# Dequantization product moved from GpSimd to VectorE, and start-up work redistributed among the projections

## The diff under test

The product of codes and scales becomes a step of its own ("product") on VectorE. Token units 0 and 1 are normalized and transposed within the unpacking, each with its own statistics, and units 2 and 3 among the projections, which now spread over 26 entries instead of 24. Three of the five blocks of `w_attn` are split within the unpacking and two (1 and 3) among the projections, with waits for as many as each projection needs; the fold of the value bias (`fold_rows`, `fold_bias`, `bias`) and the second loads of the input (`load_x`) move there as well. The numbers of feed-forward pieces issued by each block of the unpacking change a little. The core of the diff:

```diff
+SPLIT = (0, 2, 4, 1, 3)
...
-PIECES_UNPACK = (0, 0, 0, 3, 7, 11, 14, 18, 22, 25, 29, 33)
+PIECES_UNPACK = (0, 0, 2, 5, 8, 12, 15, 18, 22, 25, 29, 33)
...
-    steps += [("ln_load", 0, 0), ("codes", 0), ("codes", 1), *(("ln_load", 0, u) for u in range(1, NU)), ("codes", 2)]
-    roots = [("ln_root", 0, 1, r) for r in range(ROOT_STEPS)]
-    between = {1: norm_steps(0, 0), 4: [("ln_moments", 0, 1)], 5: [("ln_moments", 0, 2)], 6: [("ln_moments", 0, 3)],
-               7: roots[:6], 8: roots[6:], 9: [("ln_apply", 0, 1)], 10: [("ln_apply", 0, 2)],
-               11: [("ln_apply", 0, 3)]}
+    steps += [("ln_load", 0, 0), ("codes", 0), ("product", 0), ("codes", 1), ("product", 1),
+              *(("ln_load", 0, u) for u in range(1, NU))]
+    between = {0: norm_steps(0, 0), 1: [("ln_turn", 0, 0)], 6: norm_steps(0, 1)[:7], 7: norm_steps(0, 1)[7:],
+               8: [("ln_turn", 0, 1)]}
     for k in range(NC):
         ffn_until((PIECES_UNPACK[k - 1] + PIECES_UNPACK[k]) // 2 if k else 0)
         steps.append(("unpack", 2 * k))
         if k:
             steps.append(("unpack_rest", 2 * k - 1))
-        if 3 <= k + 1 < NC - 1:
+        steps += between.get(k, [])
+        if k + 2 < NC:
             steps.append(("codes", k + 2))
-        steps += between.get(k, [])
-        if k == 4:
-            steps.append(("fold_rows", 0))
-        elif 5 <= k < 10:
-            steps.append(("split_attn", k - 5))
+        if 8 <= k < 11:
+            steps.append(("split_attn", SPLIT[k - 8]))
         if 3 <= k < 11:
             steps.append(("ones", k - 3))
         ffn_until(PIECES_UNPACK[k])
         steps += [("unpack", 2 * k + 1), ("unpack_rest", 2 * k)]
-        if k == 1:
-            steps.append(("codes", 3))
-        elif k == 2:
-            steps.append(("ln_turn", 0, 0))
-        elif k == 7:
-            steps += [("fold_bias", 0), ("load_x", 0), ("load_x", NU)]
-        elif k >= 9:
-            if k < 11:
-                steps.append(("ln_turn", 0, k - 8))
-            if k == 9:
-                steps += [("bias", 0), ("bias", 1)]
-    steps += [("unpack_rest", 2 * NC - 1), ("ln_turn", 0, NU - 1)]
-    entries = [[] for _ in range(24)]
-    entries[0] += [("load_x", u) for u in range(1, NU)]
-    for n in range(4):
-        qk_steps(entries, 4 * n, 0, n)
+        if k + 2 < NC:
+            steps.append(("product", k + 2))
+    steps.append(("unpack_rest", 2 * NC - 1))
+    entries = [[] for _ in range(26)]
+    for n, at in enumerate((0, 4, 12, 16)):
+        qk_steps(entries, at, 0, n)
     for j in range(TT):
-        entries[2 + 2 * j].append(("v", 0, j))
+        entries[(2, 4, 6, 8, 14, 16, 18, 20)[j]].append(("v", 0, j))
     entries[15].append(("stage_half", 0))
+    others = [("ln_moments", 0, 2), ("ln_moments", 0, 3), *(("ln_root", 0, 2, r) for r in range(ROOT_STEPS)),
+              ("ln_apply", 0, 2), ("ln_apply", 0, 3), ("ln_turn", 0, 2), ("ln_turn", 0, 3)]
+    for n, step in enumerate(others):
+        entries[n // 2].append(step)
+    entries[11].append(("split_attn", SPLIT[3]))
+    entries[13].append(("split_attn", SPLIT[4]))
+    entries[10] += [("fold_rows", 0), *(("load_x", u) for u in range(NU + 1))]
+    entries[15].append(("fold_bias", 0))
+    entries[17] += [("bias", 0), ("bias", 1)]
     entries[-1] += [("stage_half", 1), ("stage", 0, 1)]
...
-            if b == 0 and u:
-                return stats0, mv0, rs0, 2 * (u - 1)
+            if b == 0 and u >= 2:
+                return stats0, mv0, rs0, 2 * (u - 2)
...
+                    if b == 0 and g == 1:
+                        sp.wait_ge(wa_lo, 5)
...
-                if s[0] == "codes":
-                    k = s[1]
-                    c = UNPACK[k]
-                    pool.wait_ge(sc_loaded[c // 4], 16)
-                    pool.wait_ge(codes_ready, k + 1)
-                    wait(pool, wt_full, 2 * k - 2)
-                    which, first = (c // 4, (c % 4) * 32) if c < 8 else (2, ((c - 8) // 2) * 64 + (c % 2) * 32)
-                    scale = SC[:, which, first:first + 32].unsqueeze(2).to_broadcast([P, 32, BLK])
-                    nc.gpsimd.tensor_tensor(WF[:, k % 2, :].rearrange("p (b w) -> p b w", w=BLK),
-                                            CODE[:, k % 2, :].bitcast(fp8).rearrange("p (b w) -> p b w", w=BLK),
-                                            scale, ALU.mult).then_inc(wf_ready, 1)
-                elif s[0] == "qk_third":
+                if s[0] == "qk_third":
...
-                    if k >= 2:
-                        dve.wait_ge(wf_ready, k - 1)
+                    wait(dve, wf_ready, k - 1)
...
+                elif s[0] == "product":
+                    k = s[1]
+                    c = UNPACK[k]
+                    dve.wait_ge(sc_loaded[c // 4], 16)
+                    dve.wait_ge(codes_ready, k + 1)
+                    wait(dve, wt_full, 2 * k - 2)
+                    which, first = (c // 4, (c % 4) * 32) if c < 8 else (2, ((c - 8) // 2) * 64 + (c % 2) * 32)
+                    scale = SC[:, which, first:first + 32].unsqueeze(2).to_broadcast([P, 32, BLK])
+                    nc.vector.tensor_tensor(WF[:, k % 2, :].rearrange("p (b w) -> p b w", w=BLK),
+                                            CODE[:, k % 2, :].bitcast(fp8).rearrange("p (b w) -> p b w", w=BLK),
+                                            scale, ALU.mult).then_inc(wf_ready, 1)
...
                         if b == 0:
-                            pe.wait_ge(wa_lo, 5)
+                            pe.wait_ge(wa_lo, 2 if s[2] < 4 else 5)
...
-                            pe.wait_ge(wa_lo, 5)
+                            pe.wait_ge(wa_lo, 3)
```

More of the change, by code:

```diff
@@ L335, in build @@
         flat = OP[:].rearrange("p k t -> p (k t)")
-        stats0 = flat[:, 0:36].rearrange("p (t s) -> p t s", s=6)
-        mv0 = flat[:, 36:48].rearrange("p (t s) -> p t s", s=2)
-        rs0 = flat[:, 48:60].rearrange("p (r t) -> p r t", r=2)
+        stats0 = flat[:, 0:24].rearrange("p (t s) -> p t s", s=6)
+        mv0 = flat[:, 24:32].rearrange("p (t s) -> p t s", s=2)
+        rs0 = flat[:, 32:40].rearrange("p (r t) -> p r t", r=2)
         MINUS = xT[:, 1, KT - 1, S - UNIT:].rearrange("p (n c) -> p n c", n=2)
@@ L749, in _ @@
                                             ALU.bitwise_or).then_inc(codes_ready, 1)
+                elif s[0] == "product":
[9 more added lines that the diff above has]
+                                            scale, ALU.mult).then_inc(wf_ready, 1)
                 elif s[0] == "split_attn":
                     src, dst = attn_columns(s[1])
-                    dve.wait_ge(wa_hi, s[1] + 1)
+                    dve.wait_ge(wa_hi, SPLIT.index(s[1]) + 1)
                     nc.vector.tensor_tensor(WA[:, 1, :, dst], src, WA[:, 0, :, dst].bitcast(f32),
```

## What the kernel has to compute

```python
vals = NVFP4_LUT[idx]                                   # idx: the two 4-bit codes of each byte
vals = vals.reshape(N, K // 32, 32) * scales[:, :, None] # dequantized weights
...
xn = _layernorm(x)
qkv = xn @ w_attn + b_attn
scores = where(causal, q @ k.T / sqrt(16), -1e9)
attn = (softmax(scores) @ v) @ w_proj + b_proj
gate, up = xn @ Wg.T, xn @ Wu.T
ffn = (gelu_tanh(gate) * up) @ Wd.T
return x + attn + ffn
```

## Baseline

| | before |
|---|---|
| median of 3 runs | 1255.52 us |
| the profiled execution: its own time, span | 1256.05 us, 1254.3 us |
| PE (TensorE) busy | 1162.2 us (93%) |
| DVE (VectorE) busy | 865.2 us (69%) |
| ACT (ScalarE) busy | 759.7 us (61%) |
| POOL (GpSimd) busy | 504.5 us (40%) |

### Its profile

The page is one execution under the profiler, slowest core; times in us unless marked ns, Lnnn a source line. Parts: engine busy times, 40 slices in busy tenths (PEclk is TensorE's granted clock), DMA queues, the critical chain, the costliest instruction groups (busy, mean ns, idle before and its releaser), DMA issues.

```text
span 1254.3 us, 22909 instructions
## 1 busy us (share of the span) xinstructions
PE 1162.2 (93%) x8396; PEld 855.9 (68%) x8396; DVE 865.2 (69%) x2239; ACT 759.7 (61%) x1550; POOL 504.5 (40%) x469
## 2 busy tenths in 40 slices
PE   5779899899999999899999999999999999999997
PEld 4668677667776776677776776767756666666666
DVE  7867776687859667585866767487686667677623
ACT  3674366566665566566665655656666555576772
POOL 3534543434443344534443343534434243433343
PEclk8889999999999999999999999999999999999999
DMA  6105011324231043413312133402422033302001
GB/s 153 43 25 185 19 52 59 88 67 118 88 94 48 11 134 102 111 60 89 98 52 68 35 106 116 113 23 68 134 80 65 10 119 102 102 9 66 22 26 51
DMA packets 71535, 94.48 MB, mean 75 GB/s; under 512 B 9984, under 2 KB 57984, under 8 KB 71424
## 3 DMA queue, kind: packets, MB, share of 16 engines
q1 hardware_dynamic: 63760, 86.54, 23.0%
q10 hardware_dynamic: 7664, 6.49, 1.7%
HBM read 48.57 MB, written 44.04 MB: 74 GB/s over the span
## 4 chain that ended last, share of the span: by engine, by line
PE 67%; DVE 18%; DMA 6%; issue 3%; ACT 2%; POOL 2%; SPq 1%; POOLq 0%; DVEq 0%; ACTq 0%
PE bank L927 21%; PE bank L1092 10%; PE bank L1053 10%; PE bank L1002 9%; PE bank L1038 8%; DVE bank L842 4%; PE bank L982 4%; DVE MX L840 3%; DMA QF<-in_L_attn_encodings 3%; DMA QS<-qk_parts 3%; PE bank L1025 2%; DVE A L893 2%; PE bank L992 2%; DVE A L887 1%; POOL A L624 1%
## 5 line engine op out<-in xcount | busy, mean ns | idle before, releaser
L694 ACT ACTIVATE PR<-bank 128x512 f32<-128x512 f32 (+3 forms) x768 | 369.7, 492 | 349.6 <-PE bank L1038 346.4
L624 POOL TENSOR_TENSOR A<-A,U 128x512 f32<-128x512 f32 x128 | 165.6, 1293 | 352.9 <-DVE A L893 352.9
L842 DVE CUSTOM_DVE_ANT_0 bank<-bank,causal 128x128 f32<-128x128 f32 (+3 forms) x512 | 249.0, 493 | 84.4 <-PE bank L1002 81.4
L1002 PE MATMUL bank<-KS,QS 96*128 96x512 bf16 (+3 forms) x768 | 238.9, 333 | 36.8 <-DVE MX L842 15.1
L1092 PE MATMUL bank<-WD,HI 128*128 128x256 f32 x1024 | 255.6, 316 | 17.3 <-POOL LO L629 13.2
L1038 PE MATMUL bank<-QS,KS 99*128 99x512 bf16 (+3 forms) x768 | 254.4, 338 | 5.3 <-DMA QS<-MT 3.9
L927 PE MATMUL bank<-xT,WG 128*128 128x256 f32 x1536 | 250.7, 302 | 5.3 <-DVE xT L801 5.3
L927 PE MATMUL bank<-xT,WU 128*128 128x256 f32 x1536 | 249.2, 300 | 0.0
L927 PEld LDWEIGHTS bank<-xT,WG 128*128 128x128 f32 x1536 | 211.1, 192 | 29.9 <-issue 19.7
L927 PEld LDWEIGHTS bank<-xT,WU 128*128 128x128 f32 x1536 | 208.8, 191 | 19.4 <-issue 9.6
L840 DVE TENSOR_REDUCE MX<-bank 128x1 f32<-128x512 f32 x256 | 175.7, 686 | 61.8 <-PE bank L1002 60.6
(11 more groups left out here) (105 smaller groups left out, 1200.5 us busy)
## 6 DMA issues: line engine op xcount, KB each, us to landing
KS<-qk_parts SPq DMA_DIRECT2D x30, 384.0 KB, 5.8
QS<-qk_parts SPq DMA_DIRECT2D x30, 384.0 KB, 6.8
qk_parts<-PX SPq DMA_DIRECT2D x28, 384.0 KB, 2.6
head_outputs<-OD SPq DMA_DIRECT2D x32, 256.0 KB, 2.0
qk_parts<-PX SPq DMA_DIRECT2D x28, 256.0 KB, 3.0
xn_parts<-PX SPq DMA_DIRECT2D x12, 512.0 KB, 3.5
xT<-xn_parts ACTq DMA_DIRECT2D x12, 512.0 KB, 3.9
res<-in_L_attn_encodings SPq DMA_DIRECT2D x20, 256.0 KB, 3.1
```

Source lines behind the costliest of these rows:

```text
L624: nc.gpsimd.tensor_tensor(A[:, i % 2, :], A[:, i % 2, :], U[:], ALU.mult).then_inc(product, 1)
L694: nc.scalar.activation(PR[:, t % 2, h, 0:512 - off], wbank[use % 2][:, 0:512 - off], ACT.Exp, scale=0.25).then_inc(w_free, 1)
L842: nc.vector.tensor_tensor_reduce(out=bank[:, 0:w], in0=bank[:, 0:w], in1=causal[:, 512 - w:], scale=1.0, scalar=LOWEST, op0=ALU.add, op1=A ...
L1002: last = nc.tensor.matmul(dst[:, 0:k1 - k0], QS[0:KS_ROWS, g % 2, h, qb * P:(qb + 1) * P], KS[0:KS_ROWS, g % 2, h, k0:k1], start=True, sto ...
```

## Measured

New time over old: 0.9961, so close to no change.

| | before | after |
|---|---|---|
| median of 7 runs each | 1255.72 us (1254.94 to 1259.95) | 1251.84 us (1248.31 to 1255.78) |
| ratio after to before, 95% interval | | 0.9961 [0.9944, 0.9979] |
| the profiled execution: its own time, span | 1256.05 us, 1254.3 us | 1252.01 us, 1250.3 us |
| PE, DVE busy | 1162.2, 865.2 us | 1164.8, 863.9 us |
| ACT, POOL busy | 759.7, 504.5 us | 759.4, 484.4 us |

What follows compares the result with a forecast made beforehand. Unpacking, up to about 87 us, was taken as bound by TensorE waiting for a GpSimd, ScalarE and VectorE chain, with TensorE nearly full later. 8 us saved less 2.5 given back made 5.5 us, so 1250 us, range 1242 to 1258.

Steps and rivals of the forecast that it cites:

- 8 us off the unpacking: Up to about 87 us: VectorE's load falls about 4 us and TensorE's wait for GpSimd goes in part, saving 8 us.
- 2.5 us given back in the projections: Projections, full on TensorE: two units' transposes and the bias product move in, about 2.5 us of TensorE work.
- VectorE gets back more than it takes on: Unpacking: products add some 16 us; 5.9 us on the mask, as much elsewhere and some 8 us of moved work leave.
- the fear that products would be slowed by GpSimd's remaining passes: Unpacking: part of the strongest opposing case, ending near 1261 us; chance 0.18 for slower by over 0.2%.
- The 10.2 us wait of TensorE goes: Unpacking: TensorE's transposes idle 10.2 us behind GpSimd's product; this wait goes, returning in part as a wait for VectorE.
- VectorE's free 4 us in 10: Projections: VectorE, busy 5.90 of 10.00 us, has some 4 us in 10 free for the work moved there.

## Afterwards

### Why the prediction was right

The forecast was a gain of 5.5 us to 1250 us; measured were 1251.84 us and a ratio of 0.9961, so 4.9 us. The direction held, and so did the part of the mechanism that concerns VectorE. Of the two terms of the sum, 8 us off the unpacking and 2.5 us given back in the projections, both were too small, the first by 4.4 us and the second by 5.5 us. That the total came out so near is luck.

**The main cause.** The kernel is faster because the product of codes and scales left GpSimd for VectorE. With that product moved alone, and everything else as before, the kernel took 1250.85 us, a ratio to before of 0.9951 [0.9933, 0.9968]: the whole gain. With the other half of the diff alone (token units 2 and 3, two weight blocks and the value bias moved among the projections, the product still on GpSimd) it took 1262.53 us, a ratio of 1.0048 [1.0027, 1.0068]: slower.

**VectorE gets back more than it takes on: right, and under-sized.** The forecast put 16 us of products on VectorE against 12 us by which its other instructions would get shorter, and 8 us of work moved out, so a load 4 us lower in the unpacking. With the product alone moved, products added 17.1 us and VectorE's busy time in the unpacking rose by only 0.6 us, so 16.5 us came back. With the whole change its busy time there fell by 11.7 us (68.48 to 56.80 us). The mask that lost most, a step over 128x512 codes, went from 0.90 to 0.42 us in the mean. What each engine does to the other is a hold: before, a mask issued at 31.42 us, half a microsecond into a GpSimd product, took 2.14 us and ended just after it; a mask by itself took 0.41 us. The Trainium skill's page "SBUF — State Buffer" (Who interferes with whom) calls it an exclusive lock of a port pair that VectorE and GpSimd share; for a VectorE instruction in a two-port mode it says that whoever issues first keeps the pair for the whole instruction while the other fully blocks, and it says that a VectorE instruction with two inputs in SBUF contends too. The trace agrees, in both directions. After the change it is GpSimd's pass, issued 0.16 us behind a product of VectorE, that waits:

```profile
52.64 1.22 DVE L747 TENSOR_TENSOR QS<-PR 128x1024 f32<-128x1024 fp8e4 x1
52.80 2.18 POOL L614 TENSOR_TENSOR A<-A,U 128x512 f32<-128x512 f32 x1 [8.54 <-DVE A L893]
```

That timeline of the kernel after (start, duration) shows 2.18 us for a pass whose shortest took 1.28 us. The product itself never lengthened there: all twelve lie between 1.218 and 1.234 us. So the fear that products would be slowed by GpSimd's remaining passes did not come true in the kernel after; with the product alone moved it did a little, 1.42 us in the mean.

**The 10.2 us wait of TensorE goes: wrong.** TensorE's wait for products was read as a sum over twelve of them. Of it 8.1 us was one wait, for the first product at the start, and 7.4 us of that stayed. The unpacking became shorter all the same, by 12.4 us rather than 8 us. Of this, moving the product alone gave 7.4 us: TensorE's same matmuls took 4.9 us less busy time at a higher granted clock (0.85 instead of 0.81 from 20 us on), and it waited 2.6 us less. Which of the two followed from the other was not tried. The clock of a stage is known from one profiled execution of each kernel; over whole executions it was no higher with the product moved (0.981 against 0.982 before), so the gain in total time is not a gain of clock. Moving the other work gave the remaining 5.0 us, but only 1.3 us while the product was still on GpSimd.

**The projections give back 2.5 us: wrong in size.** They gave back 8.0 us (20.89 to 28.86 us), of which 3.9 us is TensorE's busy time and 4.1 us its waiting. The forecast counted TensorE's moved work and took VectorE's free 4 us in 10 for enough. It was not: VectorE's busy time in that stage rose from 12.20 to 22.83 us, up to 9.58 us in 10, and its small steps stand ahead of what TensorE needs. With the moments, roots and scaling of units 2 and 3 put into the end of the unpacking, where VectorE stood idle, the stage took 25.33 us with the same matmuls: 23.08 us busy at the full clock, so the moved TensorE work alone is 2.2 us, near the forecast's 2.5. The other 5.7 us of the give-back was a clock of 0.94 there (1.6 us) and waiting (4.1 us, of which 2.2 us stayed in that version). In total time that version's ratio was 0.9939 [0.9914, 0.9964], which is not clearly better than the whole change.

**What is left open.** A run with spare, unused products on GpSimd took 1275.38 us, 1.5% more than before, so GpSimd's passes cost without anyone waiting for their results. Whether they cost more by holding up VectorE or by delaying GpSimd's own later passes was not separated there: TensorE's wait for the latter rose from 3.0 us after the change to 16.5 us in that run. Against the second speaks that this wait did not fall when the product alone was moved off GpSimd (7.7 us before, 8.2 us then). How VectorE's 16.5 us became TensorE's 7.4 us is argued and not shown. And with the product on VectorE the moved work brings no measurable gain in the end (0.9961 with it, 0.9951 without): 5.0 us gained in the unpacking, 8.2 us lost in the projections.

### What to carry to other kernels

Before giving elementwise work to GpSimd to relieve VectorE, compare the mean of VectorE's instructions with their shortest: the difference is an estimate of what all of GpSimd's passes cost there. Here 16.5 us came back when the products left GpSimd, about as much as the 17.1 us that they take on VectorE. The Trainium skill's page "Perfetto Trace Analysis" (Optimizing Scalar/DVE Operations) warns that moving work between those two might not help because they share a port; here the move back to VectorE alone was worth 0.49%. Read an idle total by its longest wait before counting on it, and judge free time on an engine by the order of its steps, not by its busy share.

### What was not expected of the hardware

A very small instruction is held for as long as a large one: before, a step over 128x6 integers, issued 0.15 us into a GpSimd product, took 1.79 us, while its neighbours in the same chain took 0.17 us. With the product alone moved to VectorE the same step took 0.17 us. The first two rows are from the timeline of the kernel before, the third from that of the kernel with the product alone moved:

```profile
58.15 1.91 POOL L598 TENSOR_TENSOR QS<-PR 128x1024 f32<-128x1024 fp8e4 x1 [3.55 <-PE bank L948]
58.30 1.79 DVE L779 TENSOR_SCALAR OP<-OP 128x6 int32<-128x6 int32 x1
```

```profile
54.68 0.17 DVE L781 TENSOR_SCALAR OP<-OP 128x6 int32<-128x6 int32 x1
```

GpSimd's remaining passes still do it: in the kernel after, a step over 128x2 floats, issued 0.12 us into a GpSimd pass of 1.27 us, took 1.17 us.
